# A decoder layer on eight cores: value bias as three bf16 terms, value weight rounded by GpSimd, other steps for reciprocals, key scaling and sums, and a reordered last stage

## What was changed

The value bias goes through the same split into three bf16 terms as the query and key biases, on ScalarE and GpSimd; the table that it is multiplied with becomes bf16 and selects three rows where it selected one. GpSimd rounds the value weight in four instructions ahead of the loop, where VectorE did it in one at step -2. In VectorE's step the scaling of projections comes ahead of the other extra work, and the three parts of `dve_ctx` come one step earlier. ScalarE's absolute sums stand at other steps. ScalarE's queue issues the last of the 16 `hz` transfers, and the second token tile's last sum comes ahead of the first tile's output.

```diff
-        chunk_in = keep("chunk_in", [P, 4, S])
+        chunk_in = keep("chunk_in", [P, 4, S], BF16)
-            SUM_AT = dict(zip((0, 1, 3, 5, 7, 10, 12, 14, 20, 22, 24, 27, 29, 31), range(2, LOOPED)))
+            SUM_AT = dict(zip((1, 5, 6, 7, 9, 12, 14, 15, 18, 20, 22, 24, 28, 30), range(2, LOOPED)))
@@ pe_v
-                    last = pe.matmul(bank[:, block_of(j)], chunk_in[:, j, tok], b_tmp[:, 0, 0, :], start=False, stop=j == 3)
+                    last = pe.matmul(bank[:, block_of(j)], chunk_in[:, j, tok], bias_parts["v"][:], start=False, stop=j == 3)
@@
+            def pool_weight_int(pool, i):
+                w = WEIGHTS[i]
+                pool.wait_ge(E("w_scaled"), i - 1)
+                for k in range(KD):
+                    last = pool.tensor_scalar(w_int[w][:, k], w_raw[w][:, k], MAGIC, -MAGIC, ALU.add, ALU.add)
+                last.then_inc(E("w_int"), 1)
@@ GpSimd, ahead of the loop
                 pool_weight_scaled(pool, 2)
+                pool_weight_int(pool, 2)
+                pool_split_rest(pool, 2)
+                pool_split_low(pool, 2)
@@ TensorE, ahead of the first value projection
-                            pe.wait_ge(E("split0"), 3)
+                            pe.wait_ge(E("split_low"), 3)
@@ ScalarE, ahead of the loop
-                for p in range(2):
-                    act_sum(act, p)
+                act_split_high(act, 2)
+                act_sum(act, 0)
+                act_split_middle(act, 2)
+                act_sum(act, 1)
@@ VectorE, in the loop
-                    for k in range(KD): ... dve_weight_max
-                    if ... dve_weight_scale
-                    if ... dve_sum
-                    for part in range(3):
-                        if n - 1 - part in MISC_AT and MISC_AT[n - 1 - part][0] == "ctx":
-                            dve_ctx(dve, MISC_AT[n - 1 - part][1], part)
                     if n in MISC_AT: ... dve_y, dve_nm, dve_total
+                    for part in range(3):
+                        if n - part in MISC_AT and MISC_AT[n - part][0] == "ctx":
+                            dve_ctx(dve, MISC_AT[n - part][1], part)
+                    for k in range(KD): ... dve_weight_max
+                    if ... dve_weight_scale
+                    if ... dve_sum
...
-                    if n == W_V_AT:
-                        dve_weight_int(dve, 2, w_raw["v"])
@@ SyncE
-                    for i in range(FK):
+                    for i in range(FK - 1):
@@ ScalarE, behind its last hy copy
+                    act.wait_ge(E("f_int"), LOOPED + 2)
+                    act.wait_ge(E("hy"), HP)
+                    at = spread_row(FK - 1)
+                    act.dma_start(hz[at:at + SPREAD * (P // FK - 1) + 1:SPREAD], hy[:, FK - 1]).then_inc(E("hz_in"), 16)
@@ VectorE, at the end
                     last_stats(0)
+                    last_sum(1)
                     last_out(0)
-                    last_sum(1)
                     last_stats(1)
                     last_out(1)
@@ host, the table behind chunk_in
-                                     (rows[:, None] // 32 == np.arange(4 * CB) // CB) & (rows[:, None] % 32 == np.arange(4 * CB) % CB)], 1).astype(np.float32)
+                                     (rows[:, None] // 32 == np.arange(4 * CB) // CB) & (rows[:, None] % CB == np.arange(4 * CB) % CB) & (part < 3)[:, None]], 1).astype(np.float32)
```

More of the change, by code:

```diff
@@ L452, in pe_free @@
                     pe.wait_ge(E(name), count)
-            SUM_AT = dict(zip((0, 1, 3, 5, 7, 10, 12, 14, 20, 22, 24, 27, 29, 31), range(2, LOOPED)))
+            SUM_AT = dict(zip((1, 5, 6, 7, 9, 12, 14, 15, 18, 20, 22, 24, 28, 30), range(2, LOOPED)))
             SUM_AT.update(zip((68, 69), range(LOOPED, LOOPED + 2)))
             ROUND_AT = dict(zip((16, 18, 20, 22, 24, 26, 28, 30, 36, 38, 40, 42, 44, 46, 48, 50), range(LOOPED)))
-            W_V_AT, W_O_AT, O_SCALED_AT, X_AGAIN_AT, MIX_AT = -2, 33, 29, 36, (4, 12)
+            W_O_AT, O_SCALED_AT, X_AGAIN_AT, MIX_AT = 33, 29, 36, (4, 12)
             def pe_v(pe, kt, bank):
@@ L1070, in dve_loop @@
                             dve_total(dve, i, bank_of(what, i))
+                    for part in range(3):
+                        if n - part in MISC_AT and MISC_AT[n - part][0] == "ctx":
+                            dve_ctx(dve, MISC_AT[n - part][1], part)
+                    for k in range(KD):
+                        if MISC_AT.get(n + 8 - k, ("", 0))[0] == "rows":
+                            dve_weight_max(dve, 3, w_raw["o"], slice(k, k + 1))
+                    if MISC_AT.get(n + 4, ("", 0))[0] == "rows":
+                        dve_weight_scale(dve, 3)
+                    if n + 1 in MISC_AT and MISC_AT[n + 1][0] == "total":
+                        dve_sum(dve, MISC_AT[n + 1][1])
                     if n == STEPS + LAG - 1:
```

## The computation

```python
# self-attention, 32 heads of 16, everything quantized to int4
result, ch_bias, n = _chunk_decompose(hidden)      # per chunk of 64 tokens: bias per channel, scale per group
WV = _quant_weight(v_weight).T                     # round(w / s), s = max|w| / 7 per output row
def proj(w_orig, w_dq_t, b):
    return result @ w_dq_t + ch_bias @ w_orig.T + b
Q, K, V = proj(q...) * 16 ** -0.5, proj(k...), proj(v...)
ctx = softmax(Q @ K.T) @ V
r2, cb2, n2 = _chunk_decompose(ctx)
x = layernorm(x + r2 @ WO + cb2 @ o_weight.T + o_bias)
# cross attention: a 512 x 512 softmax of the context's energy, applied to x from the right
x = layernorm(x + x @ attention.T)
# feed-forward: h_bitlinear = 8-bit tokens after a Hadamard rotation, ternary weights sign(round(w / mean|w|))
x = layernorm(x + h_bitlinear(silu(gate) * up, w_down))
```

## The kernel as it stood

| | |
|---|---|
| median of 3 runs | 228.77 us (227.54 to 245.53) |
| profiled execution, its own time | 227.14 us |
| span of the slowest core in it (all: 221.4 to 225.1) | 225.1 us |
| busy: PE, DVE, ACT, POOL | 186.8, 152.6, 129.5, 95.2 us |
| chain that ended last, by engine | PE 62%, DVE 16%, DMA 7%, issue 5%, ACT 4% |
| L598 ACT absolute sum of a 128x1024 piece | x24, 1055 ns each |
| L1168 POOL rounding 128x512 f32 to bf16 | x8, 618 ns each |
| L583 DVE reciprocal, share of the chain | 2% |
| feed-forward piece, issue to landing | 4.3 us median |

### One profiled run, no edit

The page is one execution under the profiler, slowest core; times in us unless marked ns, Lnnn a source line. Parts: engine busy times, 40 slices in busy tenths (PEclk is TensorE's granted clock), DMA queues, the critical chain, the costliest instruction groups (busy, mean ns, idle before and its releaser), DMA issues.

```text
span 225.1 us, 3853 instructions; the slowest of 8 cores (221.4 to 225.1 us)
## 1 busy us (share of the span) xinstructions
PE 186.8 (83%) x1423; PEld 112.7 (50%) x1423; DVE 152.6 (68%) x329; ACT 129.5 (58%) x234; POOL 95.2 (42%) x106
## 2 busy tenths in 40 slices
PE   0013999989979898898997999998698999979980
PEld 0012654436655454444463456586344888739540
DVE  0979979891405557998979797468867455327764
ACT  2037683761869786659752565656955998501710
POOL 0061097640630456999999930000414930000630
PEclk9999999995999999999997699999999999999998
DMA  4999999996000003465187652000000013330002
GB/s 112 248 338 302 310 316 304 348 302 241 1 0 3 0 3 109 172 194 181 13 277 208 204 153 86 3 0 0 3 0 1 0 50 96 99 131 3 0 0 95
DMA packets 14072, 27.61 MB, mean 123 GB/s; under 512 B 1763, under 2 KB 5347, under 8 KB 14054
## 3 DMA queue, kind: packets, MB, share of 16 engines
q1 hardware_dynamic: 14054, 27.37, 38.5%
HBM read 24.75 MB, written 0.52 MB: 112 GB/s over the span
## 4 chain that ended last, share of the span: by engine, by line
PE 62%; DVE 16%; DMA 7%; issue 5%; ACT 4%; SPq 4%; POOL 1%; POOLq 0%; ACTq 0%; DVEq 0%
PE banks L526 8%; PE banks L491 8%; PE banks L548 6%; PE banks L1251 6%; DMA xb_T<-in_vb_dram 5%; DVE neg_max L503 4%; PE banks L1273 3%; PE banks L1197 3%; PE banks L1240 3%; PE banks L1287 2%; DVE r_bc L583 2%; PE banks L305 2%; PE banks L465 2%; PE banks L358 2%; PE banks L467 2%
## 5 line engine op out<-in xcount | busy, mean ns | idle before, releaser
L503 DVE TENSOR_REDUCE neg_max<-banks 128x1 f32<-128x512 f32 x64 | 41.9, 680 | 17.5 <-PE banks L491 17.3
L536 ACT ACTIVATE probs<-banks 128x512 f32<-128x512 f32 x64 | 36.1, 596 | 30.0 <-PE banks L526 29.9
L491 PE MATMUL banks<-k_heads,q_heads 32*128 32x512 f32 x128 | 45.1, 674 | 3.8 <-DVE r_bc L583 1.7
L526 PE MATMUL banks<-q_heads,k_heads 32*128 32x256 f32 x256 | 42.9, 428 | 0.6 <-ACT probs L536 0.6
L621 POOL TENSOR_SCALAR f_raw<-f_raw,f_rec 128x1024 f32<-128x1024 f32 x24 | 29.4, 1228 | 3.4 <-DVE f_rec L616 3.4
L526 PEld LDWEIGHTS banks<-q_heads,k_heads 32*128 32x128 f32 x256 | 26.1, 199 | 6.4 <-ACT probs L536 3.7
L598 ACT ACTIVATE f_dump<-f_raw 128x1024 bf16<-128x1024 f32 x24 | 25.3, 1055 | 0.0
L491 PEld LDWEIGHTS banks<-k_heads,q_heads 32*128 32x128 f32 x128 | 12.6, 194 | 19.3 <-issue 7.8
L548 PE MATMUL banks<-probs,v_st 128*32 128x256 f32 x256 | 21.1, 406 | 0.7 <-ACT pv_sb L560 0.6
L627 POOL TENSOR_SCALAR f_int_all<-f_raw 128x1024 bf16<-128x1024 f32 x16 | 17.1, 1072 | 1.4
L1168 POOL TENSOR_SCALAR w_int<-w 128x512 bf16<-128x512 f32 x8 | 4.9, 618 | 28.7 <-ACT w L1361 28.4
(11 more groups left out here) (234 smaller groups left out, 381.2 us busy)
## 6 DMA issues: line engine op xcount, KB each, us to landing
f_raw<-in_ffn_dram SPq DMA_DIRECT2D x24, 512.0 KB, 4.3
f_raw<-hy SPq DMA_DIRECT2D x16, 128.0 KB
f_int_all<-in_xT_dram SPq DMA_DIRECT2D x4, 256.0 KB, 5.0
f_int_all<-in_q_dram SPq DMA_DIRECT2D x2, 512.0 KB, 8.2
f_int_all<-in_k_dram SPq DMA_DIRECT2D x1, 1024.0 KB, 11.6
f_int_all<-in_qT_dram SPq DMA_DIRECT2D x1, 1024.0 KB, 13.9
f_int_all<-in_kT_dram SPq DMA_DIRECT2D x1, 1024.0 KB, 14.4
f_raw<-in_v_dram SPq DMA_DIRECT2D x1, 1024.0 KB, 12.2
```

The costliest lines, as they stand in the source:

```text
L491: pe.matmul(bank_of("s", m), heads_of["q"][g % 4][row_tile(j), qt * P:(qt + 1) * P], heads_of["k"][g % 4][row_tile(j), :], start=True, sto ...
L503: dve.tensor_reduce(neg_max[:, g % 2, qt, at:at + 1], bank_of("s", m), AX.X, ALU.max, negate=True).then_inc(E("max"), 1)
L526: return pe.matmul(bank_of("t", n)[:, a * TQ:(a + 1) * TQ], heads_of["k"][g % 4][row_tile(j), kt * P:(kt + 1) * P], heads_of["q"][g % 4][r ...
L536: act.activation(probs[:, 2 * part:2 * part + 2, j, :], bank_of("t", n).rearrange("p (a t) -> p a t", t=TQ), ACT.Exp).then_inc(E("exp"), 1)
```

## Forecast, written ahead of the run

TensorE was taken to set the pace where most of the change acts. Gains of 1.2 + 2.5 + 0.7 - 0.4 + 0.65 + 0.4 = 5.05 us, plus 0.5 us from clock, took 228.3 to 222.8 us, range 219.5 to 227.0.

## On the chip

The kernel now needs 2.3% more time.

The changed kernel takes 233.87 us (median of 4 runs) where the kernel before takes 228.84 us: a ratio of 1.0229, with a 95% interval of 1.0155 to 1.0302. The changed kernel is slower beyond its interval; whether by more than 2% the interval leaves open. Executions in which the cores of one die ran longer at a lower granted clock, which came up in the kernel before as in the changed one, are left out of every ratio. Each experiment's ratio is to the kernel before on the same chip as the experiment.

What follows compares the result with a forecast made beforehand.

Steps and rivals of the forecast that it cites:

- The step that failed: Ahead of the loop: GpSimd takes VectorE's 1.22 us value-weight rounding in four pieces of about 0.62 us; 1.2 us won.
- The value bias in bf16: Four value projections: bias matmuls of 1.91 and 1.05 us shrink, about 3.2 us less TensorE work; 2.5 us counted.
- The last of the 16 hz transfers, issued by ScalarE: At the kernel's end: the transfer no longer queues behind its neighbour, saving one issue of 0.65 us.
- The tenth weight sum moved up to step 18: Loop step 18: the sum's piece may not have landed; a cost of 0.4 us counted.
- The reciprocals a step earlier: Between row maxima: the 1.74 us reciprocals fall into a wait for TensorE instead; 0.7 us gain for the three.
- The second tile's last sum ahead of the first tile's output: At the end: the sum fills the wait for the reciprocal root, winning about 0.4 us of the 0.55 us output.
- The way to the slower side: TensorE at half clock in two further stretches, about 3 us each, step 18 stalling ScalarE 2 us: 231 us.

## Looking back

### Why the prediction was wrong

The kernel was forecast to fall to 222.8 us, and it rose to 233.87 us, 1.0229 of before (1.0155 to 1.0302).

**Main cause: the price of the rounding on GpSimd.** The step that failed says that GpSimd takes the rounding of the value weight over from VectorE "in four pieces of about 0.62 us (the page's price for the same shape)" and that 1.2 us are won. The price came from a row of the same shape with another pair of operations, a multiplication and an addition. The change adds a number and takes it away again, two additions, and each piece took 1.92 us. The four took 7.61 us and the bias split waited behind them, so the first value projection started at 55.1 us where it had started at 51.6 us. With a multiply-add in the same four instructions (the weight left unrounded) each took 0.618 us, the projection started at 50.5 us, and the kernel took 1.000 (0.997 to 1.003) of the kernel before. In this kernel the pair of additions costs 2.3% of the time, about 5 us of 229 us, which is as much as the whole measured loss; what the other parts win and lose cancels out. The price depends on what stands around the roundings: put alone into the kernel before, without the bias split behind them, they cost 0.8% (1.0046 to 1.0111), with the projection's start at 53.6 us. The rounding moved back to VectorE, all else as changed, gave 1.0125 (1.0087 to 1.0164), with the start at 52.1 us. So at 0.62 us a piece GpSimd would indeed have won over VectorE, 1.000 against 1.0125; a form that rounds at that price was not tried.

The Trainium skill, page "GPSIMD Engine Reference", section 7, states that a dependent float32 chain costs 4 cycles per element, at the 1.2 GHz of its section 1. An estimate from that page for 512 elements is 1.7 us, near the 1.92 us of the row; that such a chain is the reason was not shown by any run. The same page's table in section 4.1 calls one-input work roughly line-rate; two one-input rows of the same shape that differ by a factor of 3.1, 618 and 1921 ns, cannot both fit one rate, and the measurement decides.

**The value bias in bf16: the work shrank as forecast, what it is worth was not measured alone.** The forecast was 3.2 us less TensorE work, 2.5 us of it counted. The matmuls of the first projection went from 1.91 to 0.63 us, those of the others from 1.05 to 0.39 us, together 3.3 us. From the start of the first projection to the last one's matmuls it took 11.7 us before, 11.2 us in the changed kernel and 9.6 us with the multiply-add form (means of eight cores). So 2.1 us came through once the roundings were short, and 0.5 us in the kernel as changed; the granted clock differs between these kernels too, and no run changed the bias alone.

**The last of the 16 hz transfers, issued by ScalarE: wrong in sign.** The forecast took it that a second queue saves one issue of 0.65 us. The issue time was saved: on the profiled core the last issue ended 2.26 us ahead of TensorE's products in place of 1.61 us, though ScalarE's issue took 1.23 us against SyncE's 0.65 us. But from there to the first matmul that reads the transfers it took 4.1 us in place of 2.9 us (mean of eight cores), so TensorE waited longer for the landing (1.97 against 1.32 us on the profiled core). The last packets to land were those of SyncE's queue, not ScalarE's; why two queues landed later than one stays open. Behind the longer wait some cores ran the next 64 matmuls in 8.7 us in place of 7.1 us. On top of the multiply-add form, the transfer by ScalarE took 1.000 of the kernel before, the one by SyncE 0.986 (0.980 to 0.991). The Trainium skill, page "DMA: Bandwidth & Descriptors", section "Issuing engines are not separate DMA queues", says that issuing from several engines at once only saves the sequencer's time to start a transfer. The trace agrees that this time was saved, 0.65 us on the profiled core, and shows 1.3 us lost there behind it.

**The tenth weight sum moved up to step 18: right in kind, its size unclear.** A cost of 0.4 us was counted for the piece that has not landed. ScalarE waited 2.0 to 4.7 us per core for pieces, TensorE ran dry for 2 us behind one of these waits, and seven of eight cores were then granted half their clock for a while between 85 and 95 us. With the sums at their old steps both were gone, and the kernel took 0.9967 (0.9936 to 0.9998) where it took 1.000 (0.997 to 1.003) with the new ones: 0.3 points, about 0.7 us, in intervals that overlap.

**The reciprocals a step earlier: no gain seen, and a cost that the forecast did not have.** 0.7 us was counted, on the reasoning that they would fall into a wait. The new steps of the sums and VectorE's new order together, put alone into the kernel before, cost 0.5% (1.0019 to 1.0075). With the multiply-add form, the sums back at their steps and the new order kept, the stretch from the first total to the last context gather took 67.1 us, mean of eight cores, against 65.9 us before. In that kernel VectorE's 16 clamping instructions (128x1024, bf16) took 849 to 852 ns each, where they took 598 to 632 ns before: 3.5 to 4.0 us more work for VectorE on every core. The long ones lie over an instruction of GpSimd and end 0.28 us after it. What this costs in time stays open, as VectorE's order was not run alone.

**The second tile's last sum ahead of the first tile's output: right.** 0.4 us was counted; from the end of the last product to the end of the last output the profiled core went from 3.97 to 3.60 us.

**The way to the slower side** was named as a loss of clock with a stall at step 18, for 231 us. Both took place, and the time came near it: the mean granted clock fell from 0.975 to 0.946, and ScalarE waited 2.0 us or more in every core. The nearness is in part luck. The scenario had two further stretches at half clock of about 3 us; those that began before 210 us sum to 22 us per core in the changed kernel, mean of eight, against 9 us before and 14 us with the multiply-add form. So 8 of the 13 us that were added go with the two additions, a source that the scenario did not have: TensorE's longest idle stretch, 5.28 us ahead of the first value projection, came from the rounding that the forecast had booked as a gain. With the multiply-add form (the weight left unrounded) and the transfer by SyncE the kernel took 0.986 of the kernel before: 1.4% less, where 2.4% was forecast.

### What to carry to other kernels

Price an instruction on GpSimd by its operations, not by its shape alone: the same 128x512 float32 to bf16 took 0.62 us as a multiply-add and 1.92 us as two additions, and no row of the kernel before had that pair on GpSimd. When work moves to an idle engine, look at what is queued behind it there and who waits for that. When the order of one engine's work changes, look for its instructions that have become longer, and at what another engine does meanwhile. A transfer given to another queue, or a reduction moved up by two steps, is paid at its landing, and a wait that empties TensorE is paid a second time in granted clock.

### What the runs showed of the hardware that was not expected

- GpSimd's tensor-scalar with two additions took 1921 to 1945 ns in all eight cores of the changed kernel and of the one with the rounding alone, with VectorE busy beside it or idle, and 618 ns with a multiplication and an addition.
- One 128 KB transfer took 1.23 to 1.51 us to issue from ScalarE's queue, over the eight cores, and 0.65 us from SyncE's. With the 16 transfers on two queues the issues ended 0.65 us earlier on the profiled core, and from their end to the first matmul that reads the transfers it took 4.1 us in place of 2.9 us (mean of eight cores).
- VectorE's clamp of 128x1024 bf16 took 0.41 us at its shortest; begun while an instruction of GpSimd ran, it took up to 1.28 us in the loop of the kernel with the sums back, and ended 0.28 us after GpSimd's.
- Whether a core ran part of the last stage's 64 matmuls at half clock (8.7 us in place of 7.1 us) went with how long TensorE stood idle ahead of them, but the idle time did not settle it. Over eight kernels of eight cores, none of the 46 cores with 1.1 to 1.7 us of idle time did. Of the 18 with 1.9 to 2.8 us nine did: one core in the changed kernel, one with the rounding on VectorE, four with the multiply-add form and three with the sums back as well. The mean idle time was 1.8 to 2.0 us in these four kernels (ScalarE's transfer) and 1.3 to 1.4 us in the other four (SyncE's).
